# Entry of the windowed attention in pairs of tiles, and the order of its first steps

**Trace summary.** How to read it: one execution, slowest core, us unless ns; L and a number is a source line. 1 busy time by engine, 2 the same in 40 slices (tenths; PEclk the granted TensorE clock), 3 DMA queues, 4 the chain that set the end, 5 groups by cost and what they waited for, 6 DMA issues and landing times.

```text
span 1516.1 us, 39288 instructions
## 1 busy us (share of the span) xinstructions
PE 1283.3 (85%) x15688; PEld 772.0 (51%) x15688; DVE 1081.3 (71%) x1765; ACT 908.4 (60%) x1528; POOL 454.1 (30%) x431
## 2 busy tenths in 40 slices
PE   5688987898889999998846889888997999999995
PEld 3533332344557667776535333323454767766763
DVE  4677981435689999996566668614267999999947
ACT  3623447634578888885326244564345888888841
POOL 4799950024032222324124000002321222322221
PEclk9689999899899999999977799999997999999998
DMA  5000001210352223221010000000005323222200
GB/s 172 2 2 3 1 1 31 79 33 14 61 112 60 57 57 69 59 58 44 1 56 2 30 2 2 2 1 28 1 14 106 81 59 70 58 57 65 51 1 28
DMA packets 38352, 61.80 MB, mean 41 GB/s; under 512 B 15952, under 2 KB 25936, under 8 KB 37728
## 3 DMA queue, kind: packets, MB, share of 16 engines
q1 hardware_dynamic: 37952, 58.18, 15.9%
q10 hardware_dynamic: 288, 2.10, 0.3%
HBM read 19.48 MB, written 7.01 MB: 17 GB/s over the span
## 4 chain that ended last, share of the span: by engine, by line
PE 63%; DVE 13%; issue 9%; ACT 8%; POOL 3%; DVEq 2%; POOLq 1%; ACTq 1%; DMA 0%; SPq 0%
PE PS L1867 8%; DVE region L1219 5%; PE PS L1618 5%; PE PS L1852 4%; PE PS L1883 4%; PE PS L1680 4%; PE PS L1728 4%; PE PS L1740 4%; PE PS L1923 3%; PE PS L1630 3%; PE PS L1824 2%; PE PS L1660 2%; PE PS L1827 2%; ACT region L1018 2%; PE PS L1826 2%
## 5 line engine op out<-in xcount | busy, mean ns | idle before, releaser
L798 POOL TENSOR_TENSOR region<-region 128x1024 f32<-128x1024 f32 x64 | 155.4, 2428 | 465.7 <-DVE region L1403 465.7
L902 ACT ACTIVATE region<-PS 128x512 f32<-128x512 f32 x288 | 164.8, 597 | 132.8 <-PE PS L1680 91.1
L1219 DVE TENSOR_REDUCE region<-PS 128x1 f32<-128x512 f32 (+3 forms) x304 | 180.7, 651 | 74.1 <-PE PS L1633 40.8
L1630 PE MATMUL PS<-region 96*128 96x512 bf16 (+3 forms) x384 | 116.3, 355 | 27.5 <-DVE region L1219 19.5
L1867 PE MATMUL PS<-region 64*64 64x64 f32 x4096 | 137.3, 221 | 0.0
L1680 PE MATMUL PS<-region 99*128 99x512 bf16 x288 | 114.6, 419 | 23.4 <-ACT region L902 22.6
L1867 PEld LDWEIGHTS PS<-region 64*64 64x64 f32 x4096 | 128.5, 135 | 11.4 <-issue 11.4
L735 POOL TENSOR_TENSOR coef<-var,power 128x4 f32<-128x4 f32 (+2 forms) x16 | 16.2, 1011 | 340.9 <-DVEq L1136 340.9
L1852 PE MATMUL PS<-ident,region 128*128 128x128 f32 x512 | 86.3, 293 | 21.2 <-POOL region L798 12.7
L1018 ACT ACT_TABLE_LOAD x60 | 77.0, 1283 | 36.2 <-PE PS L1827 35.6
L1032 ACT COPY region<-PS 128x512 f32<-128x512 f32 x128 | 74.6, 583 | 32.3 <-PE PS L1852 32.3
(11 more groups left out here) (257 smaller groups left out, 2888.9 us busy)
## 6 DMA issues: line engine op xcount, KB each, us to landing
region<-region SPq DMA_DIRECT2D x256, 128.0 KB, 2.3
region<-parts_scratch SPq DMA_DIRECT2D x18, 128.0 KB, 2.5
X<-in_L_attn_x_dram SPq DMA_DIRECT2D x2, 1024.0 KB, 5.6
region<-in_L_ffn_factors_dram SPq DMA_DIRECT2D x2, 1024.0 KB, 6.6
out_dram<-X SPq DMA_DIRECT2D x4, 512.0 KB, 2.9
...
```

The costliest lines, as they stand in the source:

```text
L798: nc.gpsimd.tensor_tensor(PB1[:, r], PB1[:, r], PB2, ALU.add).then_inc(s_bb, 1)
L902: nc.scalar.activation(PB[:, u % (2 * G0), :], PS[:, 2 + u % 2, :], ACT.Exp).then_inc(s_p, 1)
L1219: nc.vector.reduce_max(MB[:, h:h + nh, k0 // 4], src, AX).then_inc(s_smu, 1)
L1630: last = mm(o, QT[0:SPLIT, h + q, i * P:(i + 1) * P], KT[0:SPLIT, (h + q) // HPG, k0 * P:(k0 + nk) * P], start=True, stop=not diag, skip_g ...
```

**Old kernel.**

| | us |
|---|---|
| median of 3 runs | 1512.39 (1508.68 to 1512.81) |
| the profiled execution: its time, and its span | 1517.93, 1516.1 |
| PE, DVE, ACT, POOL busy in the span | 1283.3, 1081.3, 908.4, 454.1 |
| entry of sequence 0: first projection to first maxima | 17.75 to 64.64 |
| entry of sequence 1 | 779.76 to 824.67 |
| first maxima to the maxima of tile 2, sequence 0 and 1 | 64.64 to 84.55, 824.67 to 844.15 |

**Task.**

```
q = (x @ wq)  -> 16 heads of 16;   k, v = (x @ wk), (x @ wv) -> 4 heads of 16, each used by 4 q heads
q, k = rope(q), rope(k)                       # a*cos + rotated(a)*sin
scores = q k^T * 16 ** -0.5
p_g = softmax(scores, causal);  p_l = softmax(scores, window of 32 keys)
out = 0.5 * (p_g v + p_l v) @ wo
```

**Patch.** It does five things.

1. The entry works on pairs of tiles. PE projects both tiles of a pair, DVE reads q and k of both straight from PSUM, and the factor 0.25 is in the cosines and sines (0.5 each for q and k). ACT copies the v's once DVE has read (`s_rd`, then `s_vv`), and PE projects the next pair only then: a pair holds both banks.
2. `QX` and POOL's part of the entry are gone. The parts stand in `SP` as first, first, second, third: DVE writes three of them, ACT doubles the first (`s_dup`). Each run of 32 values is two parts side by side.
3. PE turns three such runs per head, each into 32 rows of the result, 60 transposes of 128 x 32 per tile with a column position of its own each, where there were 20 of 128 x 96.
4. ACT copies the turned q heads with one instruction of 2048 elements over two banks. The banks are placed anew, and PE's first maxima wait for tiles 0 to 6 alone; tile 7 is waited for at rows 0.
5. The first steps: rows 0 stands behind the first three maxima of tile 1, and scores of tile 0 and rows 1 stand ahead of local3 of tile 0, which now waits for the copied rows of tile 1.

The diff (what is left out repeats what the functions above show):

```diff
@@ -36,7 +36,9 @@
-QX_BANKS = ((0, 1, 2), (3, 6, 7))
+QX_BANKS = ((0, 2), (6, 3))
+Q_PARTS = (1, 0, 2)
+K_PARTS = (1, 2, 0)
...
 X_BANKS = (0, 1, 2, 3, 2, 3, 2, 3)
@@ -79,14 +81,20 @@
         tail = [(f"out{n}", i - 1) for n in (1, 2, 3)] if i >= 1 else []
         if 0 <= i + 1 < NT:
             tail += [(f"local{n}", i + 1) for n in (1, 2, 3)]
-        plan += units[:G0]
+        if i == -1:
+            first = [("score", 0, 0, g) for g in range(G0)]
+            plan += maxes[:3] + [("rows", 0), tail[0]] + maxes[3:5] + [tail[1]] + maxes[5:] + [("split", 1)] + first
+            plan += [("rows", 1), tail[2]]
+            continue
+        if i != 0:
+            plan += units[:G0]
         units = units[G0:]
         if i == NT:
             plan.append(("last", NT - 1))
         if i >= 1:
             plan.append(("flush", i - 1))
-        if 0 <= i + 1 < NT:
+        if 0 < i + 1 < NT and i != 0:
             plan.append(("rows", i + 1))
         n = max(len(units), len(maxes), len(tail), 1)
...
-        RA = sb("RA", [P, 20, D0])
-        RB = sb("RB", [P, 20, D0])
-        SP1 = sb("SP1", [P, 2, 20, D0], BF16)
-        SP2 = sb("SP2", [P, 2, 20, D0], BF16)
-        SP3 = sb("SP3", [P, 2, 20, D0], BF16)
-        QX = sb("QX", [P, 2, 20, 6, D0], BF16)
+        RA = sb("RA", [P, 2, 20, D0])
+        RB = sb("RB", [P, 2, 20, D0])
+        SP = sb("SP", [P, 2, 2, 20, 4, D0], BF16)
+        arena.used = spare_at + 4160
...
@@ -749,24 +754,6 @@
             for b in range(NB):
                 root(b, "att", rstd)
-                for i in range(NT):
-                    r = i % 2
-                    pool.wait_ge(s_spl, b * NT + i + 1)
...
-                    kx = QX[:, r, H0:20]
-                    for dst, part in (
...
-                    pool.drain().then_inc(s_qx, 1)
...
@@ -862,36 +849,32 @@
                 transposed_input(b, 0)
                 act.wait_ge(s_one, b + 1)
-                for i in range(NT + 2):
-                    if i < NT:
-                        act.wait_ge(s_qkv, b * NT + i + 1)
...
-                        nc.scalar.mul(QK[:, i % 2, 0:H0, :], bank[:, 0:256].rearrange("p (h d) -> p h d", d=D0), float(D0) ** -0.5)
-                        nc.scalar.copy(QK[:, i % 2, H0:20, :], bank[:, 256:320].rearrange("p (h d) -> p h d", d=D0))
...
-                        act.drain().then_inc(s_qk, 1)
-                    if 0 < i <= NT:
...
-                        qx = QX[:, n % 2, 0:H0]
-                        dst = qx[:, :, 0:3, :]
-                        nc.scalar.copy(dst, SP1[:, n % 2, 0:H0, :].unsqueeze(2).to_broadcast(list(dst.shape))).then_inc(s_qxq, 1)
-                    if i >= 2:
-                        n = i - 2
...
+                def copy_v(t):
+                    act.wait_ge(s_rd, b * NT // 2 + t + 1)
+                    for dst, c in ((V, 320), (VW, 384)):
+                        last = nc.scalar.copy(dst[:, 2 * t:2 * t + 2, :, 0:D0],
+                                              PS[:, 4:6, c:c + 64].rearrange("p t (h d) -> p t h d", d=D0))
+                    last.then_inc(s_vv, 1)
+                def copy_parts(n):
+                    q, k = QX_BANKS[n % 2]
+                    act.wait_ge(s_qxt, b * NT + n + 1)
+                    nc.scalar.copy(QT[0:SPLIT, :, n * P:(n + 1) * P],
+                                   PS[0:SPLIT, q:q + 2, :].bitcast(BF16).rearrange("p b (h t) -> p (b h) t", h=8))
+                    nc.scalar.copy(KT[0:SPLIT, :, n * P:(n + 1) * P],
+                                   psb(k)[0:SPLIT, 0:4 * P].rearrange("p (h t) -> p h t", h=4)).then_inc(s_qt, 1)
+                for t in range(NT // 2):
+                    copy_v(t)
+                    act.wait_ge(s_sp, b * NT // 2 + t + 1)
+                    nc.scalar.copy(SP[:, t % 2, :, :, 1], SP[:, t % 2, :, :, 0]).then_inc(s_dup, 1)
+                    if t > 0:
+                        copy_parts(2 * t - 2)
+                        copy_parts(2 * t - 1)
+                copy_parts(NT - 2)
+                copy_parts(NT - 1)
...
@@ -1186,28 +1169,27 @@
                 normalized(b, "att", XF if b else X)
                 dve.wait_ge(s_first, 16 * NFIRST)
-                for i in range(NT):
-                    r = i % 2
-                    dve.wait_ge(s_qk, b * NT + i + 1)
-                    dve.wait_ge(s_qx, b * NT + max(i - 1, 0))
-                    dve.wait_ge(s_qxq, b * NT + max(i - 1, 0))
-                    qk = QK[:, r, :, :]
...
+                for t in range(NT // 2):
+                    r, half = t % 2, D0 // 2
+                    dve.wait_ge(s_qkv, b * NT + 2 * t + 2)
+                    qk = PS[:, 4:6, 0:320].rearrange("p t (h d) -> p t h d", d=D0)
+                    bc = lambda a, x, e: a[:, 2 * t:2 * t + 2, x:e].unsqueeze(2).to_broadcast([P, 2, 20, e - x])
                     nc.vector.tensor_tensor(RA[:], qk, bc(cosq, 0, D0), ALU.mult)
...
+                    nc.vector.tensor_tensor(RB[:, :, :, 0:half], qk[:, :, :, half:], bc(sinq, 0, half), ALU.mult)
+                    nc.vector.tensor_tensor(RB[:, :, :, half:], qk[:, :, :, 0:half], bc(sinq, half, D0),
+                                            ALU.mult).then_inc(s_rd, 1)
                     dve.drain()
                     nc.vector.tensor_tensor(RA[:], RA[:], RB[:], ALU.add)
                     dve.drain()
-                    nc.vector.tensor_copy(SP1[:, r], RA[:])
+                    dve.wait_ge(s_qxt, b * NT + max(2 * t - 2, 0))
+                    nc.vector.tensor_copy(SP[:, r, :, :, 0], RA[:]).then_inc(s_sp, 1)
                     dve.drain()
-                    nc.vector.tensor_tensor(RB[:], RA[:], SP1[:, r], ALU.subtract)
+                    nc.vector.tensor_tensor(RB[:], RA[:], SP[:, r, :, :, 0], ALU.subtract)
                     dve.drain()
-                    nc.vector.tensor_copy(SP2[:, r], RB[:])
+                    nc.vector.tensor_copy(SP[:, r, :, :, 2], RB[:])
                     dve.drain()
-                    nc.vector.tensor_tensor(SP3[:, r], RB[:], SP2[:, r], ALU.subtract)
+                    nc.vector.tensor_tensor(SP[:, r, :, :, 3], RB[:], SP[:, r, :, :, 2], ALU.subtract)
                     dve.drain().then_inc(s_spl, 1)
                 p = 0
                 for step in plan:
@@ -1574,34 +1556,49 @@
             for b in range(NB):
                 transpose_input(b, 0)
                 transposed(b, 0)
-                for i in range(NT + 2):
-                    if i < NT:
-                        bank = PS[:, 4 + i % 2, :]
-                        pe.wait_ge(s_qk, b * NT + max(i - 1, 0))
...
-                    if i >= 2:
-                        n = i - 2
...
-                        for h in range(20):
-                            last = nc.tensor.transpose(psb(QX_BANKS[n % 2][h // 8])[0:SPLIT, (h % 8) * P:(h % 8 + 1) * P], QX[:, n % 2, h].rearrange("p s d -> p (s d)"), identb[:])
-                        last.then_inc(s_qxt, 1)
...
-                pe.wait_ge(s_qt, (b + 1) * NT)
+                def project_qkv(i):
+                    bank = PS[:, 4 + i % 2, :]
+                    for k in range(KC):
+                        mm(bank[:, 0:384], XT[:, k, i * P:(i + 1) * P], wqkv[:, k, :], start=k == 0, stop=k == KC - 1)
...
+                    last.then_inc(s_qkv, 1)
+                def turn_parts(n):
+                    q, k = QX_BANKS[n % 2]
+                    pe.wait_ge(s_spl, b * NT // 2 + n // 2 + 1)
+                    pe.wait_ge(s_dup, b * NT // 2 + n // 2 + 1)
+                    pe.wait_ge(s_qt, b * NT + max(n - 1, 0))
+                    for h in range(20):
+                        to = psb(q + h // 8 if h < H0 else k)[:, (h % 8) * P:(h % 8 + 1) * P]
+                        for g, part in enumerate(Q_PARTS if h < H0 else K_PARTS):
+                            src = SP[:, n // 2 % 2, n % 2, h, part:part + 2, :].rearrange("p s d -> p (s d)")
+                            last = tr(to[32 * g:32 * g + 32, :], src, identb[:], tile_position=(0, 32 * g))
+                    last.then_inc(s_qxt, 1)
+                for t in range(NT // 2):
+                    if t > 0:
+                        pe.wait_ge(s_vv, b * NT // 2 + t)
+                    for i in (2 * t, 2 * t + 1):
+                        project_qkv(i)
+                    if t > 0:
+                        for n in (2 * t - 2, 2 * t - 1):
+                            turn_parts(n)
+                for n in (NT - 2, NT - 1):
+                    turn_parts(n)
+                pe.wait_ge(s_w, 16 * NLOAD)
+                pe.wait_ge(s_qt, b * NT + NT - 1)
                 pe.wait_ge(s_one, b + 1)
                 p = u = 0
                 units = [s for s in plan if s[0] == "score"]
@@ -1650,7 +1647,7 @@
                         pe.wait_ge(s_plt, b * NT + i + 1)
                         pe.wait_ge(s_s, b * BLOCKS * NT + max(i - 1, 0))
-                        pe.wait_ge(s_ms, b * NT + i + 1)
+                        pe.wait_ge(s_ms, b * NT + max(i + 1, 2))
```

(4 more changed lines are left out.)

62 lines of the change are left out of this document (12 added, 50 removed).

**Forecast.** The entry was taken as a latency chain over four engines, 45 to 47 us per sequence. 9.8 + 10.0 + 2 x 1.3 - 2 x 1.5 = 19.4 us off 1512.39 gives 1493.0; range 1484 to 1506.

**Effect.** The edit saved 1.2% of the run time.

| | before | after |
|---|---|---|
| median, range, runs | 1512.6 (1508.68 to 1514.54, 4) | 1497.61 (1491.9 to 1499.24, 4) |
| ratio, 95% interval | | 0.9878 [0.9854, 0.9902] |
| profiled execution: time, span | 1517.93, 1516.1 | 1491.90, 1490.1 |

A forecast was written before the change was run, and what follows sets the result against it.

The forecast's parts named there:

- The chain of the entry: Entry, first projection to first maxima: ACT sets the pace; first maxima 9.8 us earlier in sequence 1, 10.0 in sequence 0.
- the 2.4 us of the release: End of the entry: first maxima released after tile 6, tile 7's copy lying beside them, 2.4 us of the gain.
- The clock's 1.5 us a sequence: Entry: one slow tile on PE per sequence at the lower clock, 1.5 us lost, bounds 0 and 12.
- rival 2: Entry: the clock stays as low as in the old entry, 0.80; gain 12.8 us, time 1499.6, chance 0.15.
- the pick between the bounds: Entry, narrow transposes: 1.3 us a tile taken, between bounds of 0.6 and 3.84 us.
- Rivals 1 and 3: Transposes per tile: weight loads not hidden, 2.8 us, 1502.0, chance 0.10; or one after another, 3.84 us, 1531.0, chance 0.07.
- Rival 3: Entry: the 60 transposes run one after another, deciding from 3.63 us a tile; 1531.0, slower, chance 0.07.
- First steps, sequence 1: First maxima to maxima of tile 2: reordered PE work gains 1.3 us per sequence, bounds 0 and 3.0.
- First steps, sequence 0: The same stretch in sequence 0: the same gain of 1.3 us, bounds 0 and 3.0.
- its overlap with the plan hardly changes: POOL's next work starts 1.1 us before the first maxima instead of 2.4, so its overlap hardly changes.
- The rest of the plan: Tile 2 to the end of the attention: unchanged; a change above 2 us would make the prediction wrong.

The follow-up runs named there:

- b4: The changed kernel, but PE's first maxima wait for all eight tiles again; 1501.28 us, 0.9914 of before.
- b2: The changed kernel, with POOL beginning its constants only when split 0 is done; 1495.45 us, 0.9868 of before.
- a4: The changed kernel with the same 60 transposes per tile reordered, all heads at one column position, then the next; 1508.19 us, 0.993 of before.
- a3: The entry of before with the new plan order; 1520.28 us, 1.0013 of before.
- a2: The new entry with the plan of before and its waits; 1502.63 us, 0.9896 of before.
- c2: The changed kernel unchanged, run and profiled a third time; 1497.03 us, 0.9872 of before.
- c1: The changed kernel without POOL's rounding of the feed-forward weights; 1487.3 us, 0.9813 of before.
- b3: The changed kernel with POOL doubling the first parts in place of ACT and starting its constants after split 0; 1486.11 us, 0.9821 of before.
- c3: b3 run again unchanged, in another series; 1487.31 us, 0.9803 of before.

**Why the prediction was right, step by step.**

The forecast was 1493.0 from a gain of 19.4 us; the median is 1497.61. The three comparisons of after with before give 18.5, 23.5 and 19.4 us by their ratios, and 15.0, 22.7 and 20.5 by their medians. In the two profiles the stretches that the change touches give 23.1 us: the entries 19.9, forecast 16.8, and the first steps 3.1, forecast 2.6. That the size is met rests on the entry. The sum of the first steps is luck: its two terms were wrong by 2.2 and 1.7 us in opposite directions.

**The chain of the entry: right.** Counted from DVE's start, predicted and measured (770.02 is zero): pair 1 projected at 5.85 and 5.92, its first part doubled at 9.85 and 9.77, tile 0 copied at 12.25 and 12.02, pair 3 projected at 19.55 and 19.37, its first part doubled at 23.55 and 23.24, first maxima at 30.85 and 30.43. ACT sets the pace where the chain said so. The prices held: 1.3 us for a turned tile (1.2), casts of 0.50 (0.49, so by the rate of the casts of 320 the strided target cost nothing), 1.85 for the copy of 2048 (1.86), a pair on DVE 5.5. b4 confirms the 2.4 us of the release (2.5 and 2.2).

**The clock's 1.5 us a sequence: right in size in sequence 1, absent in sequence 0, and not in the place expected.** I expected the slow tile between projections. It was the first projection of sequence 1 (2.93 instead of 1.56, 1.4 us) and the last two turned tiles, whose 2.2 us were hidden under ACT. The granted clock of the entries is 0.91 and 0.88, above the 0.80 and 0.84 of the old ones, so rival 2 fell. The gain of sequence 1 was 8.8 us for 8.3 net, that of sequence 0 11.1 for 8.5: there the old entry had been at a clock of 0.80, and I had carried its start of DVE (6.0 us after the first projection) over; it was 5.35. b2, with two slow pairs, shows the other end of this term, 2.6 us.

**Transposes: the pick between the bounds was right; two errors in its reason cancel.** The working took 64 ns for one transpose and a gain of three from running them side by side, 21 ns each. a4 measures 48.7 ns for one in a row and a gain of 2.4, again 20 ns each. That the column position makes them cheap is shown; that the product came out is luck. Rivals 1 and 3 fell; a4 shows the value of what they describe, 48.7 ns. Its 2.9 us a tile cost 11.7 us at the end, so the term that I had to guess was the largest risk in the sum. Rival 3's range should have ended at 2.9 instead of 3.84.

**First steps, sequence 1: mis-sized, 3.5 us instead of 1.3.** The steps fell as the working has them, only sooner: the last piece of tile 1 to +9.5 (forecast +10.8), the fourth score to +11.9 (+14.3), rows 1's copy to +13.4 (+15.2), local3 to +16.0 (+18.2). Of the 2.2 us, 1.3 were there by the last piece of tile 1, and 3.5 is above the bound of 3.0 that I gave this term. I had kept the old durations, and those were at the lower level: the clock of this stretch was 0.59 before and is 0.93 now, and PE's busy time for the same work fell from 15.63 to 11.23 us. a3 (0.80, 17.0 us) and a2 (0.59, 18.8 us) show that the new order is what raises it, and that the new entry adds to it only with the new order.

```profile
808.99 0.28 PE L1627 MATMUL PS<-region 96*128 96x256 bf16 x1 [1.45 <-DVE region L1201]
809.94 0.38 PE L1679 MATMUL PS<-region 99*128 99x512 bf16 x1
813.37 0.22 PE L1668 MATMUL PS<-identb,region 128*48 128x128 bf16 x1 [1.05 <-issue]
814.02 2.46 PE L1657 MATMUL PS<-region 32*32 32x128 f32 x32 [0.44 <-ACT region L901]
```

These are rows of after that answer to the earlier trace rows: a score takes 0.38 us instead of 0.61, and local3's new wait costs 0.44 where I priced 0.8.

**First steps, sequence 0: wrong.** The step that failed is "its overlap with the plan hardly changes". It compared how long POOL overlaps the plan, not with which instruction. POOL now starts 0.17 us ahead of the first maxima (2.45 before, 1.1 in the forecast), its second memset begins 0.2 us ahead of split 0, and split 0 takes 4.2 us. At the forecast overlap it would have met it too: in c2, 0.9 us ahead, the operation took 2.00 us. b2 undoes it and finds 3.6 us. With it the term was −0.4 us instead of 1.3.

**The rest of the plan: forecast as unchanged within 2 us; it moved by −4.7 and +2.7.** By my own line that would refute the prediction. In sequence 0 the runs show no shortening: the same kernel takes 212.5, 217.8 or 220.9 us there, around the 217.2 of before. In sequence 1 the line may have been crossed: three profiles of after took 203.4, 203.4 and 202.9 us, b2 203.0, all above the 200.7 of the one profile of before. The granted clock carries it (0.89 or 0.90 instead of 0.93), and the same code stood at both levels (c1 at 199.8; b3 and c3, one kernel, at 197.7 and 205.2). Whether the change makes the lower level likelier there isn't shown; it needed more profiles of before. My line of 2 us was drawn inside what one kernel does by itself. The two profiles show 26 us because of these moves: 23.1 in entries and first steps, 2.0 in these stretches, 1.0 elsewhere.

**Open.** c3 is 9.7 us faster than c2 on the same chip, and the stretches that its edits touch account for 4.9 us. The rest would have to be a better clock elsewhere. The two profiles don't show it in the plan of sequence 0 (0.89 in both), but c3's profiled execution was one of its longer ones (1492.44). Over whole executions the clock fits: c2's five had a mean granted clock of 0.932 to 0.936, and of c3's six, three took 1481 to 1484 us at 0.939 to 0.945 and three 1491 to 1496 at 0.936 or 0.937. Why b3's edits would be granted more isn't shown.

The best version is b3: 1486.11 and 1487.31 in two series, in the second 9.7 us below after on the same chip.
